# A layered LSTM, quantised FFN and mixture kernel: the up scale made before the last gated maximum, the first two turnings of x issued by ScalarE, the first half's result between the halves of a split

### What is the reference?

```python
# x: (64, 64, 256) float32, cond_1024: (64, 256)
x = x + L0_ffn(L0_cond(x, cond_1024, ...))     # L0_cond: an LSTM over 64 steps
x = x + L1_ffn(L1_cond(x, cond_1024, ...))     # L1_cond: a tanh RNN over 64 steps

def L0_ffn(x, w_gate, w_up, w_down):           # act_qdq: 16-bit, ONE scale for the whole tensor
    x = act_qdq(x)
    up = act_qdq(x @ lpbq_dequant(w_up).T)
    gate = act_qdq(x @ lpbq_dequant(w_gate).T)
    sig = fixed_qdq_u16(sigmoid(gate))
    gate = act_qdq(gate * sig)
    o = act_qdq(gate * up)
    return o @ lpbq_dequant(w_down).T

def L1_ffn(...):                               # shared expert + top 2 of 8 experts, exact gelu
    ...
```

### Which lines change?

The scale of up is made (`up_scale`) after block 22 of the gating, ahead of the last gated product, and no longer after all gated maxima. ScalarE rounds the first two up blocks of the third pass as soon as that scale is there, and the first two gated blocks when theirs is. In the third pass VectorE takes the maximum of block p-1 after the product of block p; both third-pass loops are written out and no longer rolled. Three waits for scale steps are for fewer steps. ScalarE issues the transposes of the first two x tiles, and SyncE issues the loads of x chunks 1 and 2 before it waits for these transposes. In the units VectorE makes the second half of the next unit's split after the first half's result.

```diff
--- before.py
+++ after.py
@@ -368,10 +368,11 @@
                                        xs[:, j % XRING, :, :].rearrange("p h d -> p (h d)")
                                        ).then_inc(x_turned[j % XRING], 16)
-            turn_x(0)
-            turn_x(1)
+            sp.wait_ge(x_low, 2)
             load_x(1)
             load_x(2)
+            sp.wait_ge(x_turned[0], 16)
+            sp.wait_ge(x_turned[1], 16)
             turn_x(2)
             turn_x(3)
             load_x(3)
@@ -1012,6 +1013,10 @@
             act.wait_ge(d_x[0], 32)
             x_up(0, 0, 0)
             x_up(1, 1, 0)
+            for j in range(2):
+                act.wait_ge(x_low, j + 1)
+                act.dma_start_transpose(xt[:, j, :, :, :].rearrange("p h k c -> p (h k) c"),
+                                        xs[:, j, :, :].rearrange("p h d -> p (h d)")).then_inc(x_turned[j], 16)
             act.wait_ge(d_wx, 16)
             for i, (hi, lo, raw, scale) in enumerate(w0_parts()):
                 if i == 2:
@@ -1058,7 +1063,7 @@
                     act.wait_ge(pair_done, IT * cc + it + 1)
                     act.activation(blk(IT * cc + it), pair(it), ACT.Copy, scale=col(C_U)).then_inc(pair_free_a, 1)
-            act.wait_ge(m_step, 9)
+            act.wait_ge(m_step, 7)
             act.wait_ge(pair_free_a, 3 + BLOCKS)
             def gate_round(p):
                 act.activation(gq[p % 3], blk(p), ACT.Copy, scale=col(C_IG)).then_inc(gate_q, 1)
@@ -1072,6 +1077,7 @@
                 act.activation(gs[p % 2], blk(p), ACT.Copy, bias=32768.0, scale=32768.0).then_inc(gate_s, 1)
             gate_round(0)
+            act.wait_ge(m_step, 8)
             gate_tanh(0)
             for p in range(BLOCKS):
                 if p >= 2:
@@ -1082,18 +1088,28 @@
                 if p + 1 < BLOCKS:
                     gate_tanh(p + 1)
-            act.wait_ge(m_step, 18)
-            with act.Fori(0, CH) as cc:
-                for it in range(IT):
-                    p = IT * cc + it
-                    act.wait_ge(pair_done, 2 * BLOCKS + p + 1)
-                    act.wait_ge(prod, p + 1)
-                    act.activation(qb[it % 2], pair(it), ACT.Copy, scale=col(C_FU)).then_inc(pair_free_a, 1)
-                    act.activation(tmp_i[:, (2 + it % 2) * BLOCK:(3 + it % 2) * BLOCK], blk(p), ACT.Copy,
-                                   scale=col(C_F2)).then_inc(gated_q, 1)
-
-
-            act.wait_ge(m_step, 23)
+            act.wait_ge(m_step, 13)
+
+            def up_integers(p):
+                act.wait_ge(pair_done, 2 * BLOCKS + p + 1)
+                act.wait_ge(prod, p + 1) if p >= 2 else act.wait_ge(gated, BLOCKS - 2 + p)
+                act.activation(qb[p % 2], pair(p % IT), ACT.Copy, scale=col(C_FU)).then_inc(pair_free_a, 1)
+
+            def gated_integers(p):
+                act.activation(tmp_i[:, (2 + p % 2) * BLOCK:(3 + p % 2) * BLOCK], blk(p), ACT.Copy,
+                               scale=col(C_F2)).then_inc(gated_q, 1)
+
+            up_integers(0)
+            up_integers(1)
+            act.wait_ge(m_step, 17)
+            gated_integers(0)
+            gated_integers(1)
+            for p in range(2, BLOCKS):
+                up_integers(p)
+                gated_integers(p)
+
+
+            act.wait_ge(m_step, 22)
             def o_integers(p, it, first):
                 if not first:
@@ -1452,6 +1468,13 @@
                 dve.wait_ge(pair_done, BLOCKS + p + 1)
                 abs_max(maxes[:, 2, p:p + 1], pair(p % IT)).then_inc(pair_free_v, 1)
+            def up_scale():
+                m = spread_max(2)
+                mstep(dve.tensor_scalar(col(C_T1), m, col(C_U), 1 / QMAX, ALU.mult, ALU.mult))
+                mstep(dve.tensor_scalar(col(C_SU), col(C_T1), TINY, None, ALU.max))
+                mstep(dve.reciprocal(col(C_ISU), col(C_SU)))
+                mstep(dve.tensor_scalar(col(C_FU), col(C_ISU), col(C_U), None, ALU.mult))
+
             def gated_product(p):
                 dve.wait_ge(gate_s, p + 1)
                 dve.tensor_tensor(blk(p), gq[p % 3], gs[p % 2], ALU.mult).then_inc(gated, 1)
@@ -1470,13 +1493,10 @@
                 if p + UP_LEAD == BLOCKS - 1:
                     dve.wait_ge(pair_free_v, 3 + BLOCKS)
                     column_max(2, 2, BLOCKS)
+                if p == BLOCKS - 2:
+                    up_scale()
             dve.wait_ge(gated_max, BLOCKS)
-            m = spread_max(2)
-            mstep(dve.tensor_scalar(col(C_T1), m, col(C_U), 1 / QMAX, ALU.mult, ALU.mult))
             column_max(3, 3, BLOCKS)
-            mstep(dve.tensor_scalar(col(C_SU), col(C_T1), TINY, None, ALU.max))
-            mstep(dve.reciprocal(col(C_ISU), col(C_SU)))
-            mstep(dve.tensor_scalar(col(C_FU), col(C_ISU), col(C_U), None, ALU.mult))
             m = spread_max(3)
             mstep(dve.tensor_scalar(col(C_T2), m, col(C_SG16), 1 / QMAX, ALU.mult, ALU.mult))
             mstep(dve.tensor_scalar(col(C_S2), col(C_T2), TINY, None, ALU.max))
@@ -1484,15 +1504,21 @@
             mstep(dve.tensor_scalar(col(C_F2), col(C_T3), col(C_SG16), None, ALU.mult))
             mstep(dve.tensor_scalar(col(C_T4), col(C_S2), col(C_SU), None, ALU.mult))
             assert n_step == 18
-            with dve.Fori(0, CH) as cc:
-                for it in range(IT):
-                    p = IT * cc + it
-                    dve.wait_ge(gated_q, p + 1)
-                    dve.wait_ge(pair_free_a, 3 + BLOCKS + p + 1)
-                    dve.tensor_tensor(blk(p), qb[it % 2], tmp_i[:, (2 + it % 2) * BLOCK:(3 + it % 2) * BLOCK],
-                                      ALU.mult).then_inc(prod, 1)
-                    dve.wait_ge(prod, p + 3)
-                    abs_max(maxes[:, 1, ds(p, 1)], blk(p)).then_inc(prod_max, 1)
+            def up_product(p):
+                dve.wait_ge(gated_q, p + 1)
+                dve.wait_ge(pair_free_a, 3 + BLOCKS + p + 1)
+                dve.tensor_tensor(blk(p), qb[p % 2], tmp_i[:, (2 + p % 2) * BLOCK:(3 + p % 2) * BLOCK],
+                                  ALU.mult).then_inc(prod, 1)
+
+            def product_top(p):
+                dve.wait_ge(prod, p + 3)
+                abs_max(maxes[:, 1, p:p + 1], blk(p)).then_inc(prod_max, 1)
+
+            for p in range(BLOCKS):
+                up_product(p)
+                if p:
+                    product_top(p - 1)
+            product_top(BLOCKS - 1)
             dve.wait_ge(prod_max, BLOCKS)
             m = greatest(4, 1, BLOCKS)
             mstep(dve.tensor_scalar(col(C_T1), m, col(C_T4), 1 / QMAX, ALU.mult, ALU.mult))
@@ -1759,8 +1785,8 @@
                     part_low(EARLY_PARTS + FILL_AT.index(m))
-            def unit_split(i, u):
-                for b in range(2):
+            def unit_split(i, u, parts=(0, 1)):
+                for b in parts:
                     n = 2 * i + b
                     cols = slice(b * 2 * UROWS, (b + 1) * 2 * UROWS)
                     dve.wait_ge(u_gelu, n + 1)
@@ -1771,7 +1797,7 @@
                     dve.wait_ge(u_hi, n + 1)
                     dve.tensor_tensor(lo, hfr[u % 2][:, cols], hi, ALU.subtract).then_inc(u_lo, 1)
-            def unit_result(i, g, u):
+            def unit_result(i, g, u, then):
                 e = dve.value_load(unit_i[0:1, 0, ds(i, 1)], min_val=0, max_val=E)
                 dve.wait_ge(u_load[u], 16 * g + 16)
                 if not (isinstance(g, int) and g == 0):
@@ -1780,6 +1806,8 @@
                                   tail32[:, u, :, SLOTS:SLOTS + 1].rearrange("p h a -> p (h a)"),
                                   consts[:, K_TRASH + HALVES * u:K_TRASH + HALVES * (u + 1)], ALU.min).then_inc(u_dst, 1)
                 for h, done, made in ((0, u_down_a, u_half), (1, u_down, u_y)):
+                    if h and then is not None:
+                        unit_split(*then, (1,))
                     dve.wait_ge(done, i + 1)
                     dve.tensor_scalar(yr[u][:, h * D:(h + 1) * D], ps[:, 4 + 2 * (u % 2) + h, 0:D],
                                       tail32[:, u, h, ds(e, 1)], None, ALU.mult).then_inc(made, 1)
@@ -1790,9 +1818,11 @@
                 count = LAST if last else RING
                 for u in range(count):
                     i = RING * g + u
+                    then = None
                     if not (last and u + 1 >= count):
-                        unit_split(i + 1, (u + 1) % RING)
-                    unit_result(i, g, u)
+                        then = i + 1, (u + 1) % RING
+                        unit_split(*then, (0,))
+                    unit_result(i, g, u, then)
             units(0, False)
             with dve.Fori(1, TURNS - 1) as g:
```

### What did one profiled run look like?

One profiled execution on the slowest core, in us unless ns is written; L12 is line 12 of the kernel. 1 busy time (PEld: TensorE's weight loads), 2 busy tenths in 40 slices (PEclk: granted clock), 3 DMA queues, 4 the chain that ended last, 5 costly groups with the idle time before them and its releaser, 6 DMA issues.

```text
span 927.3 us, 28085 instructions
## 1 busy us (share of the span) xinstructions
PE 838.4 (90%) x10526; PEld 639.0 (69%) x10527; DVE 626.4 (68%) x1389; ACT 498.2 (54%) x985; POOL 217.7 (23%) x179
## 2 busy tenths in 40 slices
PE   6999999996999988599689998999898999999994
PEld 5898888884444433244378886777567888888884
DVE  5677777787645999899866746565734656656653
ACT  4666666655444999588645646466632233233231
POOL 1000000000000000000000002766572445886665
PEclk9999999998999999799799999999999999999998
DMA  6516101120000000000025456245427866987664
GB/s 180 105 20 147 34 17 23 22 39 14 1 0 1 1 0 0 0 1 0 0 46 127 110 131 165 104 135 176 133 84 166 115 87 92 122 115 108 100 97 46
DMA packets 122065, 66.32 MB, mean 72 GB/s; under 512 B 90866, under 2 KB 115845, under 8 KB 121991
## 3 DMA queue, kind: packets, MB, share of 16 engines
q1 hardware_dynamic: 106094, 42.01, 21.9%
q0 software_dynamic: 15856, 23.27, 12.9%
q10 hardware_dynamic: 40, 0.01, 0.0%
HBM read 19.20 MB, written 28.27 MB: 51 GB/s over the span
## 4 chain that ended last, share of the span: by engine, by line
PE 56%; DVE 24%; ACT 7%; issue 5%; POOL 3%; DMA 2%; SPq 1%; ACTq 0%; POOLq 0%; DVEq 0%
PE ps L682 12%; PE ps L911 11%; PE ps L928 10%; PE ps L603 7%; DVE maxes L1437 6%; PE ps L708 5%; DVE big L1457 3%; POOL rows L512 3%; PE ps L724 2%; ACT big L984 2%; PE ps L744 2%; DVE cstate L1311 2%; DVE big L1314 2%; ACT big L978 2%; PE ps L788 2%
## 5 line engine op out<-in xcount | busy, mean ns | idle before, releaser
L550 POOL DMA_INDIRECT out<-tmp,wt_l x78 | 126.6, 1623 | 93.2 <-issue 49.3
L1210 ACT ACTIVATE tmp<-ps,b_t 128x256 f32<-128x256 f32 x156 | 65.5, 471 | 146.8 <-PE ps L911 142.9
L504 POOL MEMSET wt_l<- 128x532 f16 x1 | 0.5, 541 | 553.8 <-PE ps L708 553.8
L682 PE MATMUL ps<-xh,wt_h 128*128 (+1 forms) x288 | 111.3, 387 | 16.7 <-DVE maxes L1437 9.7
L603 PE MATMUL ps<-big 128*128 128x64 f16 x3072 | 102.2, 193 | 16.2 <-DVE big L1319 15.2
L911 PE MATMUL ps<-big 128*128 128x256 f16 x936 | 108.9, 273 | 5.0 <-issue 2.5
L603 PEld LDWEIGHTS ps<-big 128*128 128x128 f16 x3072 | 95.2, 98 | 25.7 <-DVE big L1319 24.4
L682 PE MATMUL ps<-xh,wt_l 128*128 (+1 forms) x288 | 111.0, 385 | 0.0
L682 PE MATMUL ps<-xl,wt_h 128*128 (+1 forms) x288 | 110.9, 385 | 0.0
L1437 DVE TENSOR_REDUCE maxes<-big (+1 forms) x72 | 87.5, 1218 | 32.2 <-ACT big L1059 28.7
L928 PE MATMUL ps<-big 128*128 x936 | 108.5, 273 | 0.2 <-DVE big L1772 0.2
(11 more groups left out here) (249 smaller groups left out, 1609.5 us busy)
## 6 DMA issues: line engine op xcount, KB each, us to landing
tmp<-in_L_ffn_rw SPq DMA_DIRECT2D x16, 512.0 KB, 4.5
out<-xn SPq DMA_DIRECT2D x16, 256.0 KB, 4.1
rows<-wt_l POOLq DMA_DIRECT2D x1, 1862.0 KB, 10.0
xn<-in_x SPq DMA_DIRECT2D x2, 768.0 KB, 7.7
out<-tmp,wt_l POOLq DMA_INDIRECT x78
big<-in_L_cond_Wx SPq DMA_DIRECT2D x1, 1024.0 KB, 5.4
big<-in_L_cond_Wh SPq DMA_DIRECT2D x1, 1024.0 KB, 7.3
xn<-in_x SPq DMA_DIRECT2D x2, 512.0 KB, 6.0
```

The source lines that it names most:

```text
L550: pool.indirect_dma_start(out[:, :], bass.IndirectOffsetOnAxis(dst_i[:, at:at + 1], 0), yr[u][:, h * D:(h + 1) * D], None, bounds_check=T ...
L682: mm = pe.matmul(o, w[:, piece, k * P:(k + 1) * P], r[x][:, k, :, :], start=n == 0, stop=n == 5)
L1210: ins = act.activation(hfr[u % 2][:, ht * UROWS:(ht + 1) * UROWS], ps[:, 2 * (u % 2) + b, (ht % 2) * UROWS:(ht % 2 + 1) * UROWS], ACT.Gelu ...
```

### How long did it take before?

| | |
|---|---|
| time, median of 3 | 930.34 us |
| the profiled execution's own time | 929.08 us |
| its span | 927.3 us |
| TensorE (PE) busy | 838.4 us, 90% |
| VectorE (DVE) busy | 626.4 us, 68% |
| ScalarE (ACT) busy | 498.2 us, 54% |
| GpSimd (POOL) busy | 217.7 us, 23% |
| chain that ended last | PE 56%, DVE 24%, ACT 7%, POOL 3% |

### What happened to the run time?

Run time went up by 0.58%.

The changed kernel takes 935.09 us (median of 8 runs, 931.9 to 938.7) against 929.81 us before (median of 8, 927.24 to 931.91): a ratio of 1.0058, 95% interval 1.0041 to 1.0075. It is slower. The profiled execution took 931.9 us, the fastest of its kernel, and its span is 930.2 us; before they were 929.08 and 927.3. So the trace shows the places of the loss, 2.9 us of it where the medians have 5.28.

What follows compares the result with a forecast made beforehand. TensorE was taken to hold the third pass (20.00 of 20 us busy) and the units. Gains of 1.3 + 0.6 + 0.4 + 0.9 = 3.2 us gave 927.1, shaded to 927.3 us; range 925.5 to 929.8.

Steps and rivals of the forecast that it cites:

- The up scale one block earlier lets TensorE resume 2.3 us sooner: Hand-over from gating to third pass: up scale made one block earlier, TensorE resumes near 386.9, 2.3 us gained.
- The third pass stays TensorE's, one more reduction at its end gives 1.0 us back: Third pass: TensorE holds it; VectorE's extra reduction between last product and last maximum loses 1.0 us, net 1.3 gained.
- Fewer scale steps give 0.4 us ahead of the gating: Ahead of the gating: waits for fewer scale steps give about 0.4 us.
- 1.3 + 0.6: Passes: 1.3 us net from the hand-over, 0.6 from fewer scale steps (0.4 ahead of the gating, 0.2 after the pass).
- The x loads leave 2.3 us earlier, which gives 0.4 us: Start: first tanh waits for x until 18.38; x loads leaving 2.3 us earlier give 0.4 us.
- ScalarE's issues delay the weight split by 1 us, inside its slack: Start: ScalarE issuing the transposes delays the weight split by 1 us, inside its slack.
- In the units TensorE stays the limit: Units: TensorE stays the limit; no gain or loss counted.
- The strongest way to slower: Units: VectorE's late second half costs TensorE 0.1 us in each of 39, 3.9 us; third pass gives nothing; about 932.5.
- The earlier first result gives 0.9 us at the end: End: GpSimd's last four scatters run back to back; the first half's result made earlier gives 0.9 us.

### Why was the prediction wrong?

The forecast was 927.3 us, from 925.5 to 929.8, with 0.68 for faster and 0.07 for slower; measured were 935.09 us against 929.81 before.

**Main cause.** The new order in the units puts the second half of the next split (VectorE splits the next unit's gelu output into a high and a low half, and TensorE's next down product needs it) behind VectorE's wait for a scatter to land. With the order of the units put back alone, the changed kernel took 930.04 us, so the order costs 5.05 us; with only that wait moved between the halves in the kernel before, it took 935.15 us against 929.75 us.

The chain is this. VectorE may overwrite a result buffer only when the scatter of four units ago has landed. GpSimd issues two scatters a unit, 1.85 us apart, and they land 3.8 to 5.0 us later (median 4.0). By the kernel's text it also starts a new expert only when the scatters of all earlier experts have landed, and early in the units nearly every unit is a new expert's. So it idles 3.0 to 4.2 us before each, and in the trace after its units begin at 743.40, 750.08, 757.29 and 764.70, about 7 us apart, where TensorE needs 5.24 us a unit (2 x 2.62). GpSimd falls behind until the four buffers are used up, and VectorE idles 3.04 and 4.43 us for a landed scatter.

Before, VectorE waited nearly as long for the same scatters (3.59 and 3.77 us), but both halves of the next split were done by then, and TensorE had its input. After, one was not, and TensorE stood still for 0.60 and 2.15 us and ran one product in 4.47 us and not 2.78. With one scatter a unit in place of two (half of the output left out), and the wait still between the halves, VectorE waited for no landed scatter, TensorE had no such idle time, and the kernel took 926.25 us, of whose 8.9 us less the shorter end explains 3.9.

**Step by step.**

- *The up scale one block earlier lets TensorE resume 2.3 us sooner.* Right: the gap from the turned up column to the first matmul shrank from 11.07 us (378.18 to 389.25) to 8.79 (380.18 to 388.97). The up scale's 1.85 us on VectorE (383.35 to 384.97 is 1.62, and the next product waits until then) were nearly as forecast.
- *The third pass stays TensorE's, one more reduction at its end gives 1.0 us back.* The limit was right. The reduction came back (two in a row at the end, 448.18 to 450.55), but cost less: from the start of the pass's last matmul to the first rounding of the output it was 8.16 us before (445.60 to 453.76) and 8.59 after (444.44 to 453.03), 0.43 more, with the 0.2 us that one scale step fewer gives already taken off. So the reduction gave back about 0.6 us and not 1.0.
- *Fewer scale steps give 0.4 us ahead of the gating.* Missed: ScalarE's first rounding came 0.4 us sooner after the maximum, but the up column came no sooner (378.50 against 376.47, the same 2.0 us late as the pass began). What sets that stretch in its place was not tested.
- *Measured by itself*, the part in the passes took the time from 929.75 to 927.88 us, 1.9 us: the size forecast for it (1.3 + 0.6). That the sizes meet is in part luck. By the two steps above it gains 2.28 - 0.43 = 1.85 us, since the 0.4 that never came ahead of the gating is made up by the reduction that cost 0.4 less. The rest of the 2.7 us in the trace of the changed kernel is a stretch at half clock that happened to be 2.5 us long and not 4.25.
- *The x loads leave 2.3 us earlier, which gives 0.4 us.* Wrong. They left earlier and landed later: the 384 KB pair took 11.3 us and not 6.7, the first two turnings 9.4 and not 4.3 in the median, and the first tanh, which waits for x, came at 20.95 and not 18.38. With the units put back, the kernel took 930.04 us with the new start and 927.88 us with the old one: 2.2 us lost, though the runs spread enough for this to be barely clear of zero. The sum had taken the landing time as a constant, in a stretch in which the transfer engines were busy 0.77 of the first 20 us before the change. With the same two turnings on ScalarE's queue but the loads held until they had been issued, turnings and loads landed in 5.2 and 6.9 us again. A rule of the Trainium skill bears on this (DMA: Bandwidth & Descriptors, Queues, rings and completion order): each transfer engine takes turns, packet by packet, between the queues it has work for. By that rule two streams that are queued at once stretch each other, and these landing times agree. The time of the kernel with only the turnings moved, 931.12 us against 929.75, is too uncertain to say how much of the 2.2 us the landing times account for.
- *ScalarE's issues delay the weight split by 1 us, inside its slack.* Right as far as the rows show: ScalarE's part of it begins at 9.39 and not 8.31, and TensorE's first product with x then waits until 15.18 for a turned tile (issued at 6.68, landed 8.4 us later).
- *In the units TensorE stays the limit.* Wrong, and the step that set the sign. The forecast gave no row for it, and its slower case took only the wait for TensorE's first half as new ahead of the second half of the split. That wait is harmless: alone in the kernel before, it gave 930.97 us against 930.51. The wait for the scatter stands in the same function, ahead of the first result, and VectorE's waits in the kernel before had it with 19.7 us in 11 waits.
- *The strongest way to slower*, 932.5 us by 0.1 us in every unit, had the right place and the wrong wait: the loss sits in a few units early in the stage, where GpSimd is behind, and is not spread over 39. Its other half, a third pass that becomes VectorE's, did not come.
- *The earlier first result gives 0.9 us at the end.* Right: measured against the start of the last but one down product, the last scatter came 8.75 us later (913.03 to 921.78) and before 9.62 us (909.38 to 919.00): 0.87 us. It could not make up for the 5 us lost ahead of it.

The three parts are 1.9 us won (passes), 2.2 lost (start) and 5.05 lost (units). That they add up to the measured loss says nothing by itself, since they are the steps of one chain of medians, 929.75, 927.88, 930.04 and 935.09. A check from outside that chain is the wait moved alone in the kernel before: 5.4 us, beside the 5.05.

What stays open: the medians lose 5.3 us (the changed kernel) and 5.4 us (only the wait moved), and their profiled executions 2.8 and 3.2 us against the profiled one before. For the changed kernel the granted clock may explain this: the profiled execution had 0.977 in the mean and the one before 0.972, and among the changed kernel's eight executions those at 0.969 took 936.3 and 937.4 us. For the other (0.973) it does not. That slower executions have more or longer waits of this kind fits, but no trace of one was taken.

### What carries over to other kernels?

Before an operation is moved behind another, list every wait that the other stands behind, those for transfers and freed buffers too, and look for it in the view of waits over the whole stage, not in one quiet iteration. A wait that costs nothing where it stands, because the work for the critical engine is already done, can hold that engine once such work is put behind it: here VectorE's waits of 3.04 and 4.43 us for a scatter then cost TensorE 0.60 and 2.15 us and a slow product. Where the transfer engines are busy (0.77 of the first 20 us here), issuing a load earlier beside transfers of a second queue can make both land later: take the landing time from the trace as a thing that changes.

### What did the runs show that was not expected?

Two requests in flight from two queues at the start: x loads that left 2.36 us earlier took 4.6 us longer, and so landed about 2.2 us later, and turnings took 9.4 us and not 4.3. A scatter that adds to the output lands 3.8 to 5.0 us after its issue while GpSimd issues one each 1.85 us, so that a buffer ring of four units, 21 us of TensorE's work, was used up. And the stretch at half clock after TensorE's gap ahead of the third pass varies between executions: 3.4 to 5.9 us behind the same gap of 11.07 us (five traces), 2.5 to 5.5 us behind the same gap of 8.79 us (three traces). So one pair of traces can't show an effect of the gap on it.
